# First loads of each phase issued in the phase ahead, and a last spread split by head

### Which function is being tuned?

```python
x = x + attn_a(layernorm(x), W_qkv, W_out)        # causal, 16 key/value heads
x = x + ffn(layernorm(x), kernel, bias, a, b)     # kernel quantized to int4, plus x @ a @ b
x = x + attn_b(layernorm(x), Wq, Wk, Wv, Wo)      # rotary, no mask, 4 key/value heads
x = x + ffn(layernorm(x), kernel, bias, a, b)
```

### What was edited?

Four buffers now belong to the whole program: one x tile, one tile of attention output, one set of q operands, one of k operands, with semaphores for each use. The phase ahead issues the loads into them: the weights phase loads t1's first x tile, t1 and t2 load the first group's q and k operands of the attention behind them once their last stores are issued, and each attention loads the first tile of the residual phase behind it, between its last spread of reciprocals and its last store. The last spread of an attention becomes four loads, one per head of the group.

```diff
@@ weights_phase
                 sp.dma_start(lora_b[:, :], src["lora_b"]).then_inc(lora_loaded, 16)
+                sp.dma_start(after["x"][:, :, :], x_in[0:BANK, :].rearrange("(p s) e -> p s e", s=SUB))\
+                    .then_inc(after["loaded"], 16)
@@ project_phase (residual_phase alike, if project, with shared_kv True)
-                load_x(0, 0, 0)
...
                 rounds(body, 3)
+                for c in range(NC):
+                    sp.wait_ge(parts_stored[c], 16 * PARTS * (TILES - 1))
+                apart(sp, const["spare"])
+                load_operands(sp, after["q_ops"], after["k_ops"], q_scr, k_scr, 0, 0, False, after["loaded"])
                 for c in range(NC):
                     sp.wait_ge(parts_stored[c], 16 * PARTS * TILES)
@@ residual_phase
-                for t in range(AHEAD):
+                for t in range(1, AHEAD):
                     load(t, t // 4, t % 4)
@@ new functions
+def load_operands(sp, q_ops, k_ops, q_scr, k_scr, b, g, shared_kv, loaded):
...
+def load_rows(sp, att, x_tile, attended, x_in, r, k, loaded):
+    b, half, row = rows_of(4 * r + k, r, k)
+    for c in range(EC):
+        src = attended[bass.ds((b * NG + 2 * c) * P, 2 * P), half * BANK:(half + 1) * BANK]
+        sp.dma_start(att[:, c, :], src.rearrange("(h r) t -> h r t", r=2 * D)[:, 0:D, :]).then_inc(loaded, 16)
+    sp.dma_start(x_tile[:, :, :], x_in[bass.ds(row, BANK), :].rearrange("(s p) e -> p s e", p=P)).then_inc(loaded, 16)
@@ attention_phase, spread_recip
+                    if group + 1 < BATCH * NG:
...
+                    else:
+                        for j in range(G):
+                            sp.dma_start(recip_wide[2 * D * j:2 * D * j + 2 * D, :],
+                                         recip_scr[bass.ds(group * G + j, 1), :].broadcast_to([2 * D, T]))\
+                                .then_inc(wide_loaded, 16)
@@ attention_phase, end of the queue
                 spread_recip(BATCH * NG - 1)
+                for k in range(2):
+                    sp.wait_ge(out_stored[k], 16 * (BATCH * NG // 2 - 1))
+                apart(sp, const["spare"])
+                load_rows(sp, after["att"], after["x"], out_scr, after["x_in"], 0, 0, after["loaded"])
                 store(BATCH * NG - 1)
```

More of the change, by code:

```diff
@@ L69, in apart, with weights_phase @@
     eng.sem_inc(spare, 1)
-def weights_phase(nc, src, w, const):
+def weights_phase(nc, src, w, const, x_in, after):
     with ExitStack() as ctx:
@@ L331, in rows_of, with project_phase @@
     return b, half, b * T + half * BANK
-def project_phase(nc, tag, w, const, x_in, q_scr, k_scr, v_scr):
+def project_phase(nc, tag, w, const, x_in, q_scr, k_scr, v_scr, first, after):
     NORM, FLIP, PROJECT = range(3)
@@ L349, in project_phase @@
         sem = lambda name: ctx.enter_context(nc.semaphore(tag + name))
-        x_tile = [sb(f"x_tile{k}", [P, SUB, E]) for k in range(4)]
+        x_tile = [first["x"]] + [sb(f"x_tile{k}", [P, SUB, E]) for k in range(1, 4)]
         normed = [sb(f"normed{k}", [P, SUB, E]) for k in range(2)]
@@ L358, in project_phase @@
         proj = [ps(f"proj{k}", [P, BANK]) for k in range(USES)]
-        x_loaded = [sem(f"x_loaded{k}") for k in range(2)]
+        x_loaded = [first["loaded"], sem("x_loaded1")]
         stats_done, moments_done, std_ready = sem("stats_done"), sem("moments_done"), sem("std_ready")
@@ L543, in _, with residual_phase @@
                 rounds(body, 3)
-def residual_phase(nc, tag, w, const, x_in, x_out, attended, out_w, project=None):
+def residual_phase(nc, tag, w, const, x_in, x_out, attended, out_w, first, project=None, after=None):
     ATTEND, FFN = range(2)
@@ L566, in residual_phase @@
         sem = lambda name: ctx.enter_context(nc.semaphore(tag + name))
-        four = lambda name, shape: [sb(f"{name}{k}", shape) for k in range(4)]
+        four = lambda name, shape: [sb(f"{name}{k}", shape) if k or name not in ("x_tile", "att") else None for k in range(4)]
         two = lambda name, shape: [sb(f"{name}{k}", shape) for k in range(2)]
         sems = lambda name: [sem(f"{name}{k}") for k in range(2)]
-        x_tile = four("x_tile", [P, SUB, E])
-        att = four("att", [P, EC, BANK])
+        x_tile = [first["x"]] + four("x_tile", [P, SUB, E])[1:]
+        att = [first["att"]] + four("att", [P, EC, BANK])[1:]
         x1, x2 = four("x1_", [P, SUB, E]), two("x2_", [P, SUB, E])
@@ L585, in residual_phase @@
         y_ffn = ps("y_ffn", [P, SUB, E])
-        loaded, x2_stored = [sem(f"loaded{k}") for k in range(4)], sems("x2_stored")
+        loaded, x2_stored = [first["loaded"]] + [sem(f"loaded{k}") for k in range(1, 4)], sems("x2_stored")
         y_att_ready = sem("y_att_ready")
@@ L617, in load @@
                 def load(t, r, k):
-                    b, half, row = rows_of(t, r, k)
                     wait(sp, y_att_ready, t - 3)
[L620 to L624, removed]
                     wait(sp, x1_ready, t - 3)
                     apart(sp, const["spare"])
-                    sp.dma_start(x_tile[k][:, :, :], x_in[bass.ds(row, BANK), :].rearrange("(s p) e -> p s e", p=P))\
-                        .then_inc(loaded[k], 16)
+                    load_rows(sp, att[k], x_tile[k], attended, x_in, r, k, loaded[k])
                 def store_x(t, r, k):
@@ L677, in _ @@
                 rounds(body, STAGES)
+                if project:
+                    for c in range(NC):
+                        sp.wait_ge(parts_stored[c], 16 * PARTS * (TILES - 1))
+                    apart(sp, const["spare"])
+                    load_operands(sp, after["q_ops"], after["k_ops"], q_scr, k_scr, 0, 0, True, after["loaded"])
                 for k in range(2):
@@ L957, in _, with attention_phase @@
                 rounds(body, STAGES)
-def attention_phase(nc, tag, const, q_scr, k_scr, v_scr, out_scr, recip_scr, causal, shared_kv, layer):
+def load_operands(sp, q_ops, k_ops, q_scr, k_scr, b, g, shared_kv, loaded):
+    KH = 1 if shared_kv else G
+    for side in range(2):
+        for k in range(len(Q_PARTS)):
+            at = SIDE * side + D * k
+            src = q_scr[bass.ds((b * PARTS + Q_PARTS[k]) * E + g * G * D, G * D), :]
+            src = src.rearrange("(jj side d) t -> side d jj t", side=2, d=D)[side]
+            sp.dma_start(q_ops[at:at + D, :, :], src).then_inc(loaded, 16)
+            src = k_scr[bass.ds((b * PARTS + K_PARTS[k]) * NG * KH * D + g * KH * D, KH * D), :]
+            if shared_kv:
+                src = src.rearrange("(jj d) t -> d jj t", d=D)
+            else:
+                src = src.rearrange("(jj side d) t -> side d jj t", side=2, d=D)[side]
+            sp.dma_start(k_ops[at:at + D, 0:(KH + 1) // 2, :], src).then_inc(loaded, 16)
+def load_rows(sp, att, x_tile, attended, x_in, r, k, loaded):
[4 more added lines that the diff above has]
+    sp.dma_start(x_tile[:, :, :], x_in[bass.ds(row, BANK), :].rearrange("(s p) e -> p s e", p=P)).then_inc(loaded, 16)
+def attention_phase(nc, tag, const, q_scr, k_scr, v_scr, out_scr, recip_scr, causal, shared_kv, layer, first, after):
     KH = 1 if shared_kv else G
@@ L1037, in attention_phase @@
         sem = lambda name: ctx.enter_context(nc.semaphore(tag + name))
-        q_ops = [sb(f"q_ops{g}", [P, PAIRS, T], F16) for g in range(NG)]
-        k_ops = [sb(f"k_ops{g}", [P, KP, T], F16) for g in range(NG)]
+        q_ops = [first["q_ops"]] + [sb(f"q_ops{g}", [P, PAIRS, T], F16) for g in range(1, NG)]
+        k_ops = [first["k_ops"]] + [sb(f"k_ops{g}", [P, KP, T], F16) for g in range(1, NG)]
         v_in = [sb(f"v_in{g}", [P, NT, KH, D]) for g in range(NG)]
@@ L1054, in attention_phase @@
         scores = [ps(f"scores{k}", [P, 2, BANK]) for k in range(SM)]
-        qk_loaded = [sem(f"qk_loaded{g}") for g in range(NG)]
+        qk_loaded = [first["loaded"]] + [sem(f"qk_loaded{g}") for g in range(1, NG)]
         v_loaded = [sem(f"v_loaded{g}") for g in range(NG)]
@@ L1076, in load @@
                 def load(b, g):
[L1077 to L1088, removed]
+                    load_operands(sp, q_ops[g], k_ops[g], q_scr, k_scr, b, g, shared_kv, qk_loaded[g])
                 def load_v(b, g):
@@ L1123, in spread_recip @@
                     apart(sp, const["spare"])
-                    sp.dma_start(recip_wide[:, :],
-                                 rows.rearrange("j (o t) -> j o t", o=1).broadcast_to([G, 2 * D, T]))\
-                        .then_inc(wide_loaded, 16)
+                    if group + 1 < BATCH * NG:
+                        sp.dma_start(recip_wide[:, :],
+                                     rows.rearrange("j (o t) -> j o t", o=1).broadcast_to([G, 2 * D, T]))\
+                            .then_inc(wide_loaded, 16)
+                    else:
+                        for j in range(G):
+                            sp.dma_start(recip_wide[2 * D * j:2 * D * j + 2 * D, :],
+                                         recip_scr[bass.ds(group * G + j, 1), :].broadcast_to([2 * D, T]))\
```

(24 more changed lines are left out.)

### What did one profiled run look like?

The page is one execution under the profiler, slowest core; times in us unless marked ns, Lnnn a source line. Parts: engine busy times, 40 slices in busy tenths (PEclk is TensorE's granted clock), DMA queues, the critical chain, the costliest instruction groups (busy, mean ns, idle before and its releaser), DMA issues. The chain is left out here.

```text
span 5226.6 us, 126092 instructions
## 1 busy us (share of the span) xinstructions
PE 4805.7 (92%) x46168; PEld 1758.8 (34%) x46168; DVE 4696.2 (90%) x9136; ACT 4198.9 (80%) x8044; POOL 1374.7 (26%) x2943
## 2 busy tenths in 40 slices
PE   7979888988889887999699999999999999999799
PEld 4632222222222225776122222222222222222188
DVE  7879999999999975998899999999999999999355
ACT  3538888888888884666499999999999999999743
POOL 0004554554555453556000100001010101010122
PEclk8979999999999998999699999999999999999999
DMA  5753444344444425554111111111111111111166
GB/s 173 243 153 72 87 91 91 84 89 93 87 85 91 91 66 162 160 163 128 33 42 51 48 49 49 49 50 47 51 47 51 46 54 43 55 42 50 54 194 177
DMA packets 380763, 455.99 MB, mean 87 GB/s; under 512 B 129840, under 2 KB 274768, under 8 KB 380144
## 3 DMA queue, kind: packets, MB, share of 16 engines
q1 hardware_dynamic: 380144, 447.93, 32.7%
HBM read 265.19 MB, written 178.26 MB: 85 GB/s over the span
## 5 line engine op out<-in xcount | busy, mean ns | idle before, releaser
L1424 DVE TENSOR_REDUCE b_bank_max<-b_scores 128x2 f32<-128x1024 f32 x2048 | 2337.7, 1214 | 27.7 <-PE b_scores L1257 27.2
L1363 ACT ACTIVATE b_probs<-b_scores_t 128x512 f32<-128x512 f32 x4096 | 2226.7, 597 | 162.7 <-PE b_scores_t L1270 78.0
L1363 ACT ACTIVATE a_probs<-a_scores_t 128x512 f32<-128x512 f32 (+1 forms) x2560 | 1284.1, 555 | 292.6 <-PE a_scores_t L1270 266.4
L1288 PE MATMUL b_out_acc<-b_probs,b_v_ones 128*32 128x256 f32 x16384 | 1308.6, 391 | 45.8 <-issue 24.1
L1418 DVE CUSTOM_DVE_ANT_0 a_added<-a_scores,hide 128x128 bf16<-128x128 f32 (+3 forms) x2048 | 909.1, 486 | 93.1 <-PE a_scores L1257 74.2
L1257 PE MATMUL b_scores<-b_k_ops,b_q_ops 48*128 48x512 f16 x4096 | 792.8, 383 | 44.1 <-DVE b_bank_max L1424 26.1
L1270 PE MATMUL b_scores_t<-b_q_ops,b_k_ops 50*128 50x512 f16 x4096 | 800.7, 387 | 16.7 <-ACT b_probs L1363 14.0
L1288 PE MATMUL a_out_acc<-a_probs,a_v_ones 128*32 128x256 f32 (+1 forms) x10240 | 763.6, 370 | 2.4 <-ACT a_out_tile L1346 2.4
L1194 POOL TENSOR_SCALAR_AFFINE_SELECT a_probs<-a_probs 128x128 f32<-128x128 f32 x2048 | 556.3, 292 | 431.0 <-ACT a_probs L1363 421.4
L1257 PE MATMUL a_scores<-a_k_ops,a_q_ops 48*128 48x512 f16 (+3 forms) x3072 | 520.9, 336 | 128.8 <-DVE a_bank_max L1424 54.7
L1288 PEld LDWEIGHTS b_out_acc<-b_probs,b_v_ones 128*32 128x32 f32 x16384 | 324.5, 108 | 911.1 <-issue 496.3
(11 more groups left out here) (161 smaller groups left out, 4073.3 us busy)
## 6 DMA issues: line engine op xcount, KB each, us to landing
t_x_tile<-in_x SPq DMA_DIRECT2D x64, 512.0 KB, 4.0
a_recip_wide<-recip_a SPq DMA_DIRECT2D x64, 512.0 KB
attended_a<-a_out_tile SPq DMA_DIRECT2D x64, 512.0 KB, 9.5
b_recip_wide<-recip_b SPq DMA_DIRECT2D x64, 512.0 KB
attended_b<-b_out_tile SPq DMA_DIRECT2D x64, 512.0 KB, 2.7
a_q_ops<-q_parts_a SPq DMA_DIRECT2D x384, 64.0 KB, 5.1
a_k_ops<-k_parts_a SPq DMA_DIRECT2D x384, 64.0 KB, 5.3
b_q_ops<-q_parts_b SPq DMA_DIRECT2D x384, 64.0 KB, 2.3
```

The costliest lines, as they stand in the source:

```text
L1288: mm = nc.tensor.matmul(out_acc[32 * j:32 * j + 32, to:to + queries], v_ones[g][:, i, j % KH, :], probs[(g * NB + n) % NB_BUF][:, j, at:at ...
L1363: nc.scalar.activation(probs[(g * NB + n) % NB_BUF][:, j, 0:WIDTH[n]], scores_t[(G * NB * g + x) % ST][:, 0:WIDTH[n]], ACT.Exp, scale=unsc ...
L1424: ins = nc.vector.tensor_reduce(dst, bank[:, :, 0:hi - lo], AX.X, ALU.max)
```

### How fast was the old version?

| | |
|---|---|
| Time, median of 3 runs | 5230.84 us (5228.17 to 5231.22) |
| Profiled execution: time, span | 5228.32 us, 5226.6 us |
| Mean granted clock of TensorE | 0.978 |
| TensorE (PE) busy | 4805.7 us, 92% |
| VectorE (DVE) busy | 4696.2 us, 90% |
| ScalarE (ACT) busy | 4198.9 us, 80% |
| GpSimd (POOL) busy | 1374.7 us, 26% |
| DMA, whole span | 455.99 MB, 87 GB/s |

### Faster or slower?

The kernel needs nearly the same time, 0.48% less.

The changed kernel takes 5205.13 us (median of 6 runs, 5203.11 to 5208.4) against 5231.03 us (median of 6, 5228.17 to 5233.57): 25.9 us less, a ratio of 0.9952 with a 95% interval of 0.9939 to 0.9965.

A forecast was written before the change was run, and what follows sets the result against it. VectorE's maxima and ScalarE's exponentials set the pace over most of the span, unchanged; savings at five phase borders come off the end: 9 + 9 + 1.8 + 1.5 + 3.2 = 24.5 us, so 5206 us, range 5197 to 5216.

The forecast's parts named there:

- 9 us on each of these borders: Attention b to t3 and attention a to t2: net 9 us saved at each, from hidden wait, faster spreads and later store.
- The hidden wait for the first tile: Attention b to t3, a to t2 alike: the first matmul's last wait of 9.0 us for its loads goes.
- The split spread: Last spread of reciprocals in each attention: four in place of one land perhaps 3.5 us sooner.
- The last store behind 1 MB of early loads: End of each attention: the first 1 MB of loads queues ahead of the last store and eats 2 us.
- The second tile: Start of each residual phase: tile 1 still loads after the border and will be about 1.5 us late.
- The operand loads: Entry to attention b and a: twelve loads keep issue time, start about 1.9 us sooner; 1.8 and 1.5 us saved.
- The weights border: Weights to t1: VectorE idles 3.83 us for the first x tile; hiding that load saves 3.2 us.
- The outcome forecast as unlikely: Residual borders: early loads cost what they save, operand loads lengthen the phase ahead; 5227 us, no change (within 0.2%: 0.08).

### Why was the prediction right?

Main cause: the two borders from an attention to a residual phase (a to t2, b to t3) became 8.1 and 10.4 us shorter, from the issue of the last spread to the first matmul (21.16 to 13.04 us and 22.41 to 11.97 us). That is 18.6 of the 25.4 us that the five borders give in the traces, beside a fall in time of 25.9 us, from 5231.03 to 5205.13 us. Both halves of the change act there: with the early tile alone the kernel took 5221.04 us, with the split spread alone 5222.57 us, against 5231.83 us before, 10.8 and 9.3 us less.

- The forecast put 9 us on each of these borders, 18 in all. Measured were 18.6 up to the first matmul, and 17.6 once the 1.0 us is taken off that t2 and t3 then took longer (second tile, below). Its terms:
  - The hidden wait for the first tile, forecast at 9.0 us each, was 8.0 us at attention a and 9.0 at b. With the change the first matmul starts with the phase.
  - The split spread, forecast at 3.5 us each, brought 3.1 and 3.3 us (7.58 to 4.48 us and 7.79 to 4.52 us to the division).
  - The last store behind 1 MB of early loads, forecast to lose 2 us, lost 3.0 and 1.9 us: its issue to the border went from 3.2 us to 6.1 and 5.0 us. With the loads moved behind the store it was 3.5 us again, but the kernel took 5213.46 us, because the tile then came 5.4 and 5.6 us late.
  - The second tile, forecast 1.5 us late at each border, was not late: in t3 its matmul waited 1.41 us for VectorE, as before. It was close, for with the early tile alone it waited 2.45 us for its load. In its place t3 ran 0.8 us longer from its first matmul to its end (slower first matmuls, a short wait for the third tile) and t2 0.2 us. So this term was charged 3 us and cost 1.0. The errors nearly cancel: about 2 us too much here against 0.8 us more on the stores, 1.0 us less hidden wait and 0.6 us less on the spreads. That 18 and 17.6 lie so close is in part luck.
- The operand loads, forecast to start sooner but to keep their issue time, 1.8 and 1.5 us, brought 1.9 and 1.6 us. They stand behind the last stores and ahead of the border, so nothing covers most of their 5.6 us of issue.
- The weights border, forecast at 3.2 us, gave 3.3. With these three borders alone the kernel took 5224.55 us, 7.3 us less, where 6.5 us had been forecast.
- The outcome forecast as unlikely, early loads that eat their own gain at the residual borders, does exist in part. Without the split spread the early loads stretched it from 7.79 to 10.75 us, so a third of the hidden 9.0 us was lost. The forecast's sum had nothing for this, and needed little: in the whole change the two effects trade places. The split spread takes 4.5 us with the loads behind it, and 4.1 to 4.5 us in the two kernels without them, and the loads then delay the store instead.

The three parts alone sum to 27.4 us, and the whole fell 25.9: they add up within their intervals of about 5 us each way.

### What carries over to other kernels?

Between phases that all engines enter together, the idle time of the first engine to work, with its releaser, is what an early load can win; subtract what its traffic costs the transfers that still end the phase ahead. Look at the DMA busy share in the stretch itself: where one transfer holds it near two tenths, try to split it along an outer dimension. Here that alone won 9.3 us, about as much as the 10.8 of hiding the first tiles' loads alone. A load issued earlier wins only the time that other work covers: twelve issues moved ahead of a border but behind the last store won under 2 us.

### What I had not expected of the hardware

An early load slows a transfer issued before it, not only those behind it: the single spread went from 7.79 to 10.75 us although it was issued first, and the early loads ahead of the last store moved its landing from 2.6 to 4.5 us at one border and 5.6 at the other. The Trainium skill, "DMA: Bandwidth & Descriptors", section "Queues, rings and completion order", says that a semaphore's increment lands only after every earlier write of the same DMA engine; the late store agrees with it, but no run shows whether the rule or simply the loads' own traffic held it back. The slowed spread is another matter, its loads being issued later: the DMA engines were busy for 0.57 of that spread, against 0.18 of the spread before, and why the later loads did not wait for it stays open.

In the trace the lead at the start of attention a was partly lost while the granted clock of TensorE was low. About the same work there, first the kernel before, then the changed one (window, its us, busy us and count of PE, PEld, DVE, ACT and POOL, granted clock, DMA share, GB/s):

```profile
376.60:391.40 14.80, 12.34 (x98) 3.14 (x98) 12.45 (x40) 9.84 (x20) 4.27 (x16) 0.65 0.00 1
```

```profile
371.80:388.30 16.50, 14.45 (x96) 3.25 (x98) 12.95 (x40) 9.94 (x20) 4.28 (x16) 0.50 0.00 1
```

TensorE had been busy for about half of the 36 us ahead of it, at 0.50 (1.2 GHz) in both. In the kernel before, the pairs of matmuls over 512 columns fell from 0.61 to 0.39 us at about 387.6 us, in the trace after only at 391.5, though its work had begun about 5 us sooner. In the three profiled executions with early operands the first such short matmul starts at 391.0 to 393.3 us, in the three without at 387.6 to 387.8. The median time of the operands alone does not show the loss, with 7.3 us won against 6.9 at its borders, so whether the change moves the clock's rise or chance does stays open.
